# A conv, attention and expert kernel on TensorE: transposes on VectorE, two slots' sums together, and image 0 first

## The diff under test

- Sums are transposed by VectorE in squares of 32 x 32 as they leave PSUM (`save_sums`), divided in SBUF and transposed back (`divide_sums`, `turn_context`); the jobs "context" and "turn_context" are gone, and the combine weights are loaded with their rows in another order.
- The group means are taken by VectorE (`group_moments`); the jobs "mean" and "spread" are gone.
- The router is 4 products (32 output partitions by 256) in place of 8 (128 by 8), the result transposed by VectorE. The expert bias is a product of 96 x 128 by 96 x 512 in half precision in place of 64 rows of full precision.
- The convolution goes in 15 parts in place of 9, the projection in 8 in place of 6. In 13 pairs of slots (`TOGETHER`) the order is scores, sums, sums, scores, job, job.
- VectorE's and GpSimd's work is spread over other slots; the cosines move from the "conv" stage to the "keys" stage but for their first part.
- In steps without attention the jobs go round four banks, three of them in the scores' tiles.
- At the beginning: "pre", "conv", "keys" of image 0, then "pre", "conv" of image 1, then "pre" of image 2. SyncE loads the convolution weights, the identity, image 0 and the experts, ScalarE's queue the rest.

The diff, cut to its core:

```diff
     jobs = [(0, "tail", "expert", 7, 1)]
-    jobs += [(1 + n, "finish", "context", 2 + n, 0) for n in range(2)]
-    jobs += [(3, "finish", "turn_context", 1, 0)]
-    jobs += [(4 + n, "finish", "combine", 1, n) for n in range(2)]
-    jobs += [(6 + n, "conv", "conv", 0, n) for n in range(5)]
+    jobs += [(1 + n, "finish", "combine", 1, n) for n in range(2)]
+    jobs += [(3 + n, "conv", "conv", 0, n) for n in range(8)]
     jobs += [(11, "tail", "image", 1, 0)]
     jobs += [(12, "finish", "features", 0, 0)]
-    jobs += [(13 + 7 * i + j, "finish", "hidden", i, j) for i in range(2) for j in range(CHUNKS)]
-    jobs += [(17 + 7 * i + n, "finish", "project", i, n) for i in range(2) for n in range(3)]
-    jobs += [(27 + n, "conv", "conv", 1, n) for n in range(4)]
-    jobs += [(31 + 3 * i, "finish", "turn_tokens", i, 0) for i in range(2)]
-    jobs += [(32 + i, "conv", "tokens", i, 0) for i in range(2)]
-    jobs += [(35, "finish", "route", 0, 0)]
-    jobs += [(36 + i, "keys", "key", i, 0) for i in range(2)]
-    jobs += [(38, "pre", "mean", 0, 0), (39, "pre", "spread", 0, 0)]
-    jobs += [(40, "finish", "turn_gates", 0, 0)]
-    jobs += [(41 + i, "finish", "expert_bias", i, 0) for i in range(2)]
+    jobs += [(13 + 8 * i + j, "finish", "hidden", i, j) for i in range(2) for j in range(CHUNKS)]
+    jobs += [(17 + 8 * i + n, "finish", "project", i, n) for i in range(2) for n in range(4)]
+    jobs += [(29 + n, "conv", "conv", 1, n) for n in range(7)]
+    jobs += [(36 + i, "finish", "turn_tokens", i, 0) for i in range(2)]
+    jobs += [(38, "finish", "route", 0, 0)]
+    jobs += [(39 + i, "conv", "tokens", i, 0) for i in range(2)]
+    jobs += [(41 + i, "keys", "key", i, 0) for i in range(2)]
+    jobs += [(43, "finish", "turn_gates", 0, 0)]
+    jobs += [(44 + i, "finish", "expert_bias", i, 0) for i in range(2)]
     jobs += [(at, "finish", "expert", n // 2, n % 2)
-             for n, at in enumerate((43, 44, 45, 46, 47, 48, 49, 53, 56, 57, 58, 60, 61, 62, 63))]
-    jobs += [(50 + n, "attend", "context", n, 0) for n in range(2)]
-    jobs += [(52, "attend", "turn_context", 0, 0)]
-    jobs += [(54 + n, "attend", "combine", 0, n) for n in range(2)]
-    jobs += [(59, "finish", "image", 0, 0)]
+             for n, at in enumerate((46, 47, 48, 49, 52, 53, 54, 55, 56, 57, 58, 59, 61, 62, 63))]
+    jobs += [(50 + n, "attend", "combine", 0, n) for n in range(2)]
+    jobs += [(60, "finish", "image", 0, 0)]
...
+TOGETHER = (1, 3, 5, 7, 9, 17, 19, 25, 27, 29, 32, 34, 50)
 IN_PARTS = ("conv", "combine", "project")
-CONV_PARTS = ((0, 5, 10, 15, 21, 27), (0, 7, 14, 21, 27))
-PROJECT_PARTS = (0, 5, 10, 16)
+CONV_PARTS = ((0, 4, 7, 11, 14, 18, 21, 24, 27), (0, 4, 8, 12, 16, 20, 24, 27))
+PROJECT_PARTS = (0, 4, 8, 12, 16)
...
+def banks_in(stages):
+    return 1 if "attend" in stages else 4
...
+START = [(-3, ("pre",)), (-2, ("conv",)), (-1, ("keys",)), (-2, ("pre",)), (-1, ("conv",)), (-1, ("pre",))]
+SEQUENCE = START + [(step, stages_of(step)) for step in range(LAST + 1)]
...
+        def bank_of(stages, number):
+            place = number % banks_in(stages)
+            return bank[:, :] if place == 0 else scores[(place - 1) // 2][:, (place - 1) % 2 * HALF:((place - 1) % 2 + 1) * HALF]
...
+        conv_loads = [(raw_conv, conv_w), (ident[:], identity)]
+        expert_loads = [(raw_expert, expert_w)] + \
+            [(raw_bias[STRIP * n:STRIP * (n + 1), :], expert_b[0:4 * EXPERTS, 0:4, :].rearrange("r a c -> r (a c)"))
+             for n in range(3)]
+        loads = [(bias_conv, conv_b.rearrange("c one -> one c").broadcast_to([128, C])),
+                 (shift, theta), (ry_angle[:, 0, :], ry), (bias_combine, b_comb),
                  (w_hidden_rest[:, 0, :], w1), (bias_hidden, b1), (w_project, w2), (bias_project, b2), (gain1, g1),
-                 (offset1, beta1), (gain2, g2), (offset2, beta2), (w_router, router_w),
-                 (bias_router, router_b), (raw_expert, expert_w), (bias_expert, expert_b),
-                 (is_earlier, earlier)]
-        FILLS = 10
+                 (offset1, beta1), (gain2, g2), (offset2, beta2), (w_router_narrow, router_w),
+                 (bias_router, router_b), (is_earlier, earlier)]
+        loads += [(w_combine[STRIP * n + 16 * w:STRIP * n + 16 * (w + 1), :], w_comb[64 * w + 16 * n:64 * w + 16 * (n + 1), :])
+                  for n in range(4) for w in range(2)]
+        FILLS, PREPARED = 8, 3
         MOVES = 4
...
-            for step in range(FIRST, STEADY_FIRST):
-                body(step, step % UNROLL)
+            first_loop, end_loop = (SEQUENCE.index((step, stages_of(step))) for step in (STEADY_FIRST, STEADY_END))
+            for step, stages in SEQUENCE[1:first_loop]:
+                body(step, step % UNROLL, stages)
             with engine.Fori(STEADY_FIRST, STEADY_END - BODIES + 1, BODIES) as first:
                 for n in range(BODIES):
-                    body(first + n, (STEADY_FIRST + n) % UNROLL)
-            for step in range(STEADY_END, LAST + 1):
-                body(step, step % UNROLL)
+                    body(first + n, (STEADY_FIRST + n) % UNROLL, tuple(OFFSET))
+            for step, stages in SEQUENCE[end_loop:]:
+                body(step, step % UNROLL, stages)
...
-                        sp.wait_ge(job_taken, base + where["conv", 1, 3] + 1)
+                        sp.wait_ge(job_taken, base + where["conv", 1, 6] + 1)
+                    else:
+                        wait(sp, job_taken, base)
                     sp.dma_start(image[:], x[step + OFFSET["pre"], :, :]).then_inc(image_loaded, 16)
                 if "keys" in stages:
                     at = step + OFFSET["keys"]
-                    for which in range(2):
-                        sp.wait_ge(job_taken, base + where["key", which, 0] + 1)
-                        spill_keys(which)
+                    sp.wait_ge(job_taken, base + where["key", 0, 0] + 1)
+                    spill_keys(0)
                     sp.wait_ge(spill_done[0], 16 * MOVES * at + 16 * MOVES)
                     move_keys(0)
+                    sp.wait_ge(job_taken, base + where["key", 1, 0] + 1)
+                    spill_keys(1)
             steps(sp, step_program)
             sp.wait_ge(image_stored, 16 * IMAGES)
...
-                to = bank
+                to = bank_of(stages, number)
+                banks = banks_in(stages)
+                def taken(*which):
+                    if banks > 1:
+                        pe.wait_ge(job_taken, base + where[which] + 1)
                 if j == 0 or kind not in IN_PARTS:
-                    wait(pe, job_taken, base + number)
-                if kind == "mean":
-                    pe.wait_ge(moments_ready, at + 1)
-                    last = nc.tensor.matmul(to[:, 0:1], mean_of_group[:], channel_stats[:, 0:1], start=True, stop=True)
-                elif kind == "spread":
-                    pe.wait_ge(deviation_ready, at + 1)
-                    last = nc.tensor.matmul(to[:, 0:1], mean_of_group[:], group_stats[:, 2:3], start=True, stop=True)
-                elif kind == "conv":
+                    wait(pe, job_taken, base + max(0, number + 1 - banks))
+                if kind == "conv":
...
-                elif kind == "context":
-                    if i % 2 == 0:
-                        pe.wait_ge(sums_saved, at * QUADS + (3 + i // 2))
-                    for n in range(4):
-                        blk, which = 2 * i + n // 2, n % 2
-                        last = nc.tensor.transpose(to[:, 128 * n:128 * (n + 1)],
-                                                   sums[:, which, 128 * blk:128 * (blk + 1)], ident[:])
                 elif kind == "combine":
+                    if j == 0:
+                        pe.wait_ge(context_turned, 2 * at + i + 1)
...
-                    pe.wait_ge(gates_ready, at + 1)
-                    last = nc.tensor.transpose(to[:, 0:128], gates_wide[:].rearrange("p z a e -> p (z a e)"), ident[:])
+                    pe.wait_ge(gate_parts_ready, at + 1)
+                    for half in range(2):
+                        last = nc.tensor.transpose(to[0:3 * STRIP, :].bitcast(F16)[:, 128 * half:128 * (half + 1)],
+                                                   gate_parts[:, half, :, :].rearrange("p v r -> p (v r)"), ident16[:])
...
                 elif kind == "route":
-                    for blk in range(BLOCKS):
-                        last = nc.tensor.matmul(to[:, EXPERTS * blk:EXPERTS * (blk + 1)],
-                                                normed3_t[:, 128 * blk:128 * (blk + 1)],
-                                                w_router[:], start=True, stop=True)
+                    taken("turn_tokens", 1, 0)
+                    by_strip = normed3_t[:].rearrange("p (a n t) -> p n a t", a=BLOCKS, n=4)
+                    for n in range(4):
+                        last = nc.tensor.matmul(to[STRIP * n:STRIP * (n + 1), 0:BLOCKS * STRIP], w_router[:],
```

(215 more changed lines are left out.)

317 lines of the change are left out of this document (140 added, 177 removed).

## What the kernel has to compute

```python
# layer 0
x = x + conv3x3(group_norm(x, 32 groups), conv_w) + conv_b
# layer 1, on t = x as [32, 1024 tokens, 128]
u  = layer_norm(t)
q  = qz_ring(u.reshape(16 heads of 8) + rx_theta)      # products of cosines; queries = keys = values
a  = softmax(q @ q.T / sqrt(8)) @ q                    # 16 heads, 1024 x 1024 scores each
x1 = layer_norm(u + a @ w_comb.T + b_comb) * g1 + beta1
h  = relu((cos(x1[..., :8]) * cos(ry_theta)) @ w1.T + b1)
t  = t + layer_norm(x1 + h @ w2.T + b2) * g2 + beta2
v  = layer_norm(t)
p  = softmax(v @ router_w + router_b)                  # 8 experts, the top 2 kept and rescaled to sum 1
t  = t + sum over the chosen e of p[e] * (v @ expert_w[e] + expert_b[e])
```

## The kernel as it stood

| | |
|---|---|
| time, median of 3 (lowest to highest) | 4735.32 us (4735.28 to 4735.81) |
| profiled execution: its own time, span | 4733.11 us, 4731.3 us |
| TensorE busy | 4440.2 us, 94%; in 1000 to 4000 us of the span 2936.2 of 3000 |
| ScalarE busy | 3920.4 us, 83%; 4096 exponentials, 3918.8 us |
| VectorE, GpSimd busy | 3072.5 us, 65%; 1841.8 us, 39% |
| the two group-mean products a step, TensorE | 12.8 and 11.9 us in all |
| first scores start; last scores are done | 134.7 us; about 4592 us |
| granted TensorE clock | 1.00 from 155 to 4600 us; 0.66 to 0.77 from 40 to 155; 0.64, then 0.50 after 4600 |
| VectorE's take of an expert product | 690 ns, 512 of them |

### One profiled run, no edit

How to read it: one execution, slowest core, us unless ns; L and a number is a source line. 1 busy time by engine, 2 the same in 40 slices (tenths; PEclk the granted TensorE clock), 3 DMA queues, 4 the chain that set the end, 5 groups by cost and what they waited for, 6 DMA issues and landing times.

```text
span 4731.3 us, 91871 instructions
## 1 busy us (share of the span) xinstructions
PE 4440.2 (94%) x33764; PEld 1437.3 (30%) x33764; DVE 3072.5 (65%) x7464; ACT 3920.4 (83%) x4129; POOL 1841.8 (39%) x2056
## 2 busy tenths in 40 slices
PE   3799999999999999999999999999999999999984
PEld 1133333333323333323333332333333333332222
DVE  5356766666666666676666676666676666666444
ACT  0788888888888888888888888888898888888880
POOL 1124444334444334444333444333444433444333
PEclk8899999999999999999999999999999999999995
DMA  1100111110111110111110011111011111011000
GB/s 45 55 25 33 46 32 46 46 40 25 41 39 39 46 43 22 41 43 35 46 46 28 32 46 33 46 46 36 27 43 37 41 46 43 21 41 40 28 14 9
DMA packets 82276, 176.30 MB, mean 37 GB/s; under 512 B 6160, under 2 KB 7640, under 8 KB 81824
## 3 DMA queue, kind: packets, MB, share of 16 engines
q1 hardware_dynamic: 81824, 170.29, 11.6%
HBM read 86.31 MB, written 83.89 MB: 36 GB/s over the span
## 4 chain that ended last, share of the span: by engine, by line
PE 69%; ACT 12%; DVE 10%; issue 6%; POOL 2%; DMA 1%; SPq 0%; ACTq 0%; DVEq 0%; POOLq 0%
PE sums_acc L449 28%; ACT probs L578 12%; PE scores L429 10%; PE bank L475 9%; PE bank L538 6%; PE bank L522 6%; PE bank L487 3%; PE bank L504 2%; DVE hidden L1023 2%; POOL scratch L636 2%; PE bank L500 2%; DVE normed L818 2%; PE bank L531 1%; PE bank L527 1%; DVE scratch L860 1%
## 5 line engine op out<-in xcount | busy, mean ns | idle before, releaser
L578 ACT ACTIVATE probs<-scores 128x1024 f32<-128x1024 f32 x4096 | 3918.8, 1035 | 681.8 <-PE scores L429 617.5
L449 PE MATMUL sums_acc<-probs,values 128*32 128x512 f32 x16384 | 2186.7, 606 | 6.3 <-DVE sums L946 6.1
L429 PE MATMUL scores<-queries,keys 32*128 32x512 f16 x8192 | 809.8, 385 | 69.1 <-ACT probs L578 27.2
L627 POOL TENSOR_TENSOR hidden<-hidden 128x512 f32<-128x512 f32 x256 | 379.3, 1482 | 456.5 <-DVE hidden L1023 455.4
L1023 DVE TENSOR_TENSOR hidden<-bank,gates_unscaled 128x512 f32<-128x512 f32 x512 | 353.5, 690 | 269.8 <-PE bank L538 251.8
L602 POOL TENSOR_TENSOR variance<-token_stats,eps 128x4 f32<-128x4 f32 x256 | 78.1, 305 | 1106.4 <-DVE token_stats L810 1106.4
L449 PEld LDWEIGHTS sums_acc<-probs,values 128*32 128x32 f32 x16384 | 322.7, 108 | 473.7 <-issue 445.9
L538 PE MATMUL bank<-w_expert,normed 128*128 128x512 f16 x1536 | 431.7, 391 | 31.6 <-DVE hidden L1023 30.0
L475 PE MATMUL bank<-padded,w_conv 128*128 128x512 f16 x1728 | 431.8, 387 | 30.1 <-DVE padded L801 28.3
L429 PEld LDWEIGHTS scores<-queries,keys 32*128 32x128 f16 x8192 | 206.0, 91 | 697.6 <-ACT probs L578 317.2
L522 PEld LDWEIGHTS bank<-w_project,hidden 128*128 128x128 f32 x2048 | 246.6, 194 | 158.6 <-issue 104.0
(11 more groups left out here) (164 smaller groups left out, 4246.0 us busy)
## 6 DMA issues: line engine op xcount, KB each, us to landing
key_rows<-turned SPq DMA_DIRECT2D x128, 256.0 KB
query_rows<-turned SPq DMA_DIRECT2D x128, 256.0 KB
keys<-key_rows SPq DMA_DIRECT2D x128, 256.0 KB
queries<-query_rows SPq DMA_DIRECT2D x128, 256.0 KB
image<-in_x SPq DMA_DIRECT2D x32, 512.0 KB, 3.6
out_image<-image_out SPq DMA_DIRECT2D x32, 512.0 KB, 3.0
sums<-in_conv_w SPq DMA_DIRECT2D x1, 576.0 KB
probs<-in_expert_w SPq DMA_DIRECT2D x1, 512.0 KB
```

The costliest lines, as they stand in the source:

```text
L429: last = nc.tensor.matmul(scores[pair % 3][:, head % 2 * HALF:(head % 2 + 1) * HALF], keys[rows, quad, 128 * blk:128 * (blk + 1)], queries ...
L449: last = nc.tensor.matmul(sums_acc[STRIP * head:STRIP * (head + 1), :], values[:, blk, 8 * (quad // 2) + 2 * head + quad % 2, :], probs[:, ...
L578: nc.scalar.activation(probs[:, at % RING, :], scores[at % 3][:, :], ACT.Exp, scale=SCORE_SCALE).then_inc(probs_ready, 1)
L627: link(nc.gpsimd.tensor_tensor(pair[:, 0, :], pair[:, 0, :], pair[:, 1, :], ALU.add))
```

## Expected

The prediction took TensorE, busy 94% of the span, to bound the attention steps, down to ScalarE's floor. Savings of 256 + 62 - 15 + 40 = 343 us gave 4392 us, range 4320 to 4490.

## Timing with the edit

Change in run time: -4.9%.

The changed kernel takes 4503.55 us (median of 4 runs, 4499.47 to 4504.77) against 4735.57 us: ratio 0.9508, 95% interval 0.9492 to 0.9525. It is 232 us faster; 343 us were forecast, and the time lies 14 us above the range.

What follows compares the result with a forecast made beforehand.

Steps and rivals of the forecast that it cites:

- gains at both ends: At the kernel's beginning and in its last step: 40 us together, about 15 and about 25.
- bias and router: TensorE's expert bias falls from 73.7 to 16 us, saving about 58; its router from 64.1 to 17, saving 47.
- The removed work: In the 32 attention steps, transposes, group-mean products, bias and router work leaving TensorE save 256 us, 8 us a step.
- The pairs: Sums of two slots together: 13 pairs a step save two breaks each, 2 us a step, an estimated 62 us.
- a way to end slower: Moved VectorE work or two sums in a row starve ScalarE by over 0.17 us a slot: about 4780 us; chance 0.04.
- The exponentials as a floor: ScalarE's exponentials, 122.5 us an image, limit a step; light slots waiting for one give back perhaps 15 us in all.
- The beginning: Image 0's keys move while image 1 is convolved, hiding a 12 us transfer; weights use two queues: about 15 us.
- The end: In the last step four banks let expert products and evictions overlap; with hidden layers, bias and router about 25 us.

## Looking back

### Why the forecast had the direction and missed the size

The forecast was 4392 us, made of three things: less work for TensorE, which is busy nearly all the time; a smaller price for two slots' sums in a row; and gains at both ends. The changed kernel took 4503.6 us, 232 us faster than before in place of 343.

- **Main cause of the gain, right:** TensorE bounds a step, and what leaves its queue shortens it. Its busy time in a step fell by 9.4 us (137.7 to 128.2) where 10 were forecast. The transposes of the sums, half of the context transposes and the group-mean products are gone, and bias and router cost 25.5 and 20 us in place of 74 and 64 (forecast: 16 and 17).
- **Its two parts were mis-sized in opposite directions.** The removed work was put at 8 us a step; it is 5.8 (137.7 against 131.9 with no slots paired). One reason shows in the profile: busy times of groups overlap where one job follows another (the groups of the kernel before add up to 3199 us in a stretch in which TensorE is busy 2936), so they overstate by some 9% what leaves with them. The eight slots whose jobs went also got parts of the convolution and the projection, so the breaks between jobs, which the forecast itself priced at 0.075 us each, stayed (argued, not tested). The pairs were put at 62 us; with no slots paired the kernel takes 107 us more.
- **The step that failed: VectorE's side was not summed.** The forecast named VectorE's added work only as a way to end slower, with no price for the middle case, and took TensorE's idle time as it was. It doubled, from 3.0 to 6.0 us a step. At that rate it is 96 us in 32 steps, most of the missing 111. The forecast looked for ScalarE to starve; what happened is that TensorE waits for VectorE to take results out of the single bank of the jobs, late in each step (slots 43 to 63). The waits have two causes, both shown. Without the arithmetic of the group means, which stands in VectorE's program ahead of the take of the combine product, the kernel takes 4455.5 us, 48 less. Without GpSimd's two large additions per expert block it takes 4387.4 us, 116 less, although VectorE has all its work: the normalisation of the tokens, moved by the change into the slots in which GpSimd adds, fell back from 679 to 459 ns, that of the image from 1553 to 804 ns. With both out it takes 4363.3 us and a step 130.0 us. That is about the step that the forecast meant: it took 10 us off, and a looped step took 140.5 us before. (The forecast reckoned with 139, a mean over all steps with the last scores at about 4592 us where they end at 4600.7, and came to 129.) These runs leave work out, so they price the waits and are no better kernels.
- **A small part of that cost goes through TensorE's clock.** Between 1000 and 4000 us of the changed kernel the granted clock falls to 0.50, the lower of its two levels, five times for 3.4 us, three times right behind the wait of 1.84 to 1.91 us for the combine take. Before the change it falls twice there, without the group means' arithmetic twice, with both causes out never. Three more such stretches, at half of 3.4 us each, are 5 us in 3000 (an estimate).
- **What slows VectorE is mostly the data that GpSimd moves.** With powers of 128x4 elements in place of the additions, GpSimd as busy as before, the kernel takes 4433.8 us: 70 of the 116 us stay gained, and four normalisations beside two such powers take 1.11 us, as before the change with GpSimd nearly idle, where they take 2.89 beside the additions. This agrees with the Trainium skill, page "SBUF — State Buffer", section "Who interferes with whom": VectorE and GpSimd share a second pair of SBUF ports, and single-input instructions of VectorE in the two-port modes contend for it. The same section says that the pair is held for the whole instruction; the powers, 1.07 us each there, did not hold VectorE up, so here the measurement limits the rule. The rest, 46 us, comes with GpSimd being busy as long as before and so late with its other operations; that it is the lateness was read from the trace and not tested.
- **The exponentials as a floor, right in size.** 15 us were deducted for slots that wait for ScalarE. In the middle of the changed kernel TensorE has no such wait. Over the whole kernel its waits for exponentials grew from 27.2 to 41.1 us, 13.9 more, all in the first and the last steps; that these come off the time in full was not tested.
- **The beginning, too large.** 15 us were forecast, the first exponential came 6.3 us sooner (129.1 against 135.4). The keys' transfer went behind work as said, but SyncE's queue put the load of image 1 behind it, and the chain waits until 103.7 us for it. With that load first, the first exponential comes at 102.5 us, but only 11 us of the 26.6 reach the end (4492.4 us), because the looped steps are then 0.7 us longer.
- **The end, right:** from the end of the last sums to the last instruction 99.6 us in place of 126.2, 27 us against 25 forecast. Most expert products follow one another in different banks without waiting for VectorE; GpSimd's additions, about 3.1 us a block, set the pace there.

In sum: 104 us short in the middle, 9 at the beginning, 2 more than forecast at the end.

### What to carry to other kernels

When work moves from the bounding engine to one that is 65% busy, sum the helper's time in the very slots in which the bounding engine waits for it, in program order: one 2.7 us string of small operations ahead of a 0.65 us take cost 48 us here. Price an instruction by what stands beside it: four identical VectorE instructions took 2.89 us next to GpSimd's large additions and 1.11 us next to powers of four elements. And do not book a gain at the beginning in full: a first exponential 26.6 us sooner brought 11 us here, since the looped steps came out longer.

### What the runs showed of the hardware that was not expected

- VectorE's fp32 normalisation of 128x128 from SBUF takes 0.28 us (1.11 for four) beside a GpSimd power of 128x4 elements, and 0.72 (2.89 for four) beside GpSimd additions of 128x512 and 128x256.
- Sums of two slots in a row take 1.85 us where two single ones take 2.00. With the jobs joined as well, 13 pairs a step are worth 107 us in 32 steps, 0.26 us a pair.
- VectorE's 32 x 32 transpose of 128x512 fp32 from PSUM takes 717 ns where a copy took 691, so turning the sums on their way out of PSUM is nearly free.
- The granted clock of TensorE falls in the middle of a kernel that keeps it 95% busy. In the run with image 1's load first, after a wait of 1.83 us, it stood at 0.50 from 2503.1 to 2506.5 us, and an expert product there took 1.46 us in place of 0.82. It does not do so each time: of the ten waits of 1.84 to 1.91 us for the combine take between 1000 and 4000 us of the changed kernel, three were followed by such a stretch.
